# Streamed projection sums split by weight chunk and block, V of block 1 moved out of the stream, another order of loads and steps

**Trace summary.** One profiled execution on the slowest core, in us unless ns is written; L12 is line 12 of the kernel. 1 busy time (PEld: TensorE's weight loads), 2 busy tenths in 40 slices (PEclk: granted clock), 3 DMA queues, 4 the chain that ended last, 5 costly groups with the idle time before them and its releaser, 6 DMA issues.

```text
span 435.1 us, 10428 instructions; the slowest of 8 cores (430.3 to 435.1 us)
## 1 busy us (share of the span) xinstructions
PE 373.1 (86%) x3900; PEld 284.9 (65%) x3900; DVE 167.7 (39%) x239; ACT 181.7 (42%) x365; POOL 161.7 (37%) x188
## 2 busy tenths in 40 slices
PE   0496998646999999799979999799979999899883
PEld 0385844324778758685768768685768677776773
DVE  3500002974245526430646044612735052414622
ACT  0403026121562572627154543637262644535380
POOL 2648660357145135430360316130451226031624
PEclk9998999855999999999999999999989999999998
DMA  7999994447921422410152003310130002000112
GB/s 209 323 276 345 330 327 150 118 151 232 264 109 50 127 117 95 151 50 0 50 139 105 2 2 125 120 50 2 66 129 3 0 2 98 2 2 2 53 70 75
DMA packets 15985, 49.18 MB, mean 113 GB/s; under 512 B 1962, under 2 KB 4138, under 8 KB 15936
## 3 DMA queue, kind: packets, MB, share of 16 engines
q1 hardware_dynamic: 15936, 48.51, 34.9%
HBM read 40.11 MB, written 8.39 MB: 111 GB/s over the span
## 4 chain that ended last, share of the span: by engine, by line
PE 72%; ACT 7%; issue 6%; DVE 5%; DMA 5%; POOL 3%; SPq 1%; DVEq 0%; ACTq 0%; POOLq 0%
PE pr L717 43%; PE pr L727 6%; PE pr L604 5%; ACT ON L584 3%; DMA LDL<-ldownt 3%; DMA RING<-x 2%; PE ps L756 2%; PE po L784 2%; ACT UN L595 2%; PE pr L650 2%; PE pr L642 2%; PE pr L739 1%; PE pr L798 1%; PE po L772 1%; DVE YT L490 1%
## 5 line engine op out<-in xcount | busy, mean ns | idle before, releaser
L881 POOL TENSOR_TENSOR RING<-RING,SG 128x512 f32<-128x512 f32 x28 | 35.8, 1280 | 95.9 <-DVE SG L502 95.8
L467 DVE TENSOR_TENSOR SAB<-ps,MASKT 128x1024 bf16<-128x1024 f32 x32 | 39.1, 1223 | 75.7 <-PE ps L756 75.5
L717 PE MATMUL pr<-XNT,WF 128*128 128x256 bf16 x512 | 60.9, 280 | 5.6 <-DVE WF L457 5.6
L717 PEld LDWEIGHTS pr<-XNT,WF 128*128 128x128 bf16 x512 | 50.6, 100 | 14.3 <-issue 7.1
L595 ACT ACTIVATE UN<-pr,HALF 128x128 bf16<-128x128 bf16 x128 | 46.5, 471 | 18.5 <-PE pr L604 18.5
L717 PE MATMUL pr<-YT,WO 128*128 128x256 bf16 x448 | 53.1, 273 | 0.3 <-DVE YT L490 0.3
L490 DVE SCALAR_TENSOR_TENSOR YT<-TH,UN 128x1024 bf16<-128x1024 f32 x16 | 19.5, 1221 | 85.0 <-ACT UN L595 85.0
L717 PE MATMUL pr<-XNT,WQ 128*128 128x256 bf16 x384 | 48.1, 281 | 0.8 <-ACT XNT L521 0.8
L845 POOL TENSOR_SCALAR VEO<-MVO 128x1 f32<-128x1 f32 x16 | 5.2, 328 | 113.8 <-DVE MVO L421 113.8
L717 PEld LDWEIGHTS pr<-YT,WO 128*128 128x128 bf16 x448 | 42.1, 98 | 7.2 <-issue 1.7
L575 ACT ACTIVATE G<-pr,COLS 128x256 bf16<-128x256 f32 x64 | 26.9, 476 | 43.1 <-PE pr L717 43.1
(11 more groups left out here) (95 smaller groups left out, 515.1 us busy)
## 6 DMA issues: line engine op xcount, KB each, us to landing
RING<-x SPq DMA_DIRECT2D x16, 512.0 KB, 6.5
RING<-xt SPq DMA_DIRECT2D x16, 512.0 KB, 4.9
y<-RING SPq DMA_DIRECT2D x14, 512.0 KB, 2.7
RING<-wq SPq DMA_DIRECT2D x8, 512.0 KB, 11.0
RING<-wk SPq DMA_DIRECT2D x8, 512.0 KB, 14.8
RING<-wv SPq DMA_DIRECT2D x8, 512.0 KB, 14.1
RING<-wt SPq DMA_DIRECT2D x8, 512.0 KB, 10.8
RING<-wo SPq DMA_DIRECT2D x8, 512.0 KB, 5.0
```

The costliest lines, as they stand in the source:

```text
L467: dve.tensor_tensor(out=SAB[:, w * 1024:(w + 1) * 1024], in0=PS[:], in1=MASKT[:, w * 1024:(w + 1) * 1024], op=ALU.mult).then_inc(s_mk, 1)
L717: mm = pe.matmul(bank(st)[:, j * 256:(j + 1) * 256], WS[w][:, k * 1024 + oc * 128:k * 1024 + (oc + 1) * 128], src[:, k * 256:(k + 1) * 256 ...
L881: pool.tensor_tensor(out=acc, in0=acc, in1=SG[n % 2][:], op=ALU.add).then_inc(s_res, 1)
```

**Old kernel.**

- median of three runs: 436.02 us (435.55 to 437.63)
- the profiled execution: 436.95 us, span of its slowest core 435.1 us
- busy of that span: TensorE 373.1 us (86%), VectorE 167.7 (39%), ScalarE 181.7 (42%), GpSimd 161.7 (37%)
- loads and stores: 40.11 MB read, 8.39 MB written
- granted TensorE clock, mean of the core: 0.957
- chain of work that ended last: TensorE 72%, ScalarE 7%, issue 6%, VectorE 5%, DMA 5%, GpSimd 3%

**Reference program.**

```python
# x: (8, 2048, 1024); 16 heads of 64; chunks of 128 tokens; s: 16 decay rates
xn = layernorm(x)
q, k, v = silu(xn @ Wq), silu(xn @ Wk), silu(xn @ Wv)
# per head, chunk after chunk, with a running state kv (64 x 64):
#   o  = ((q_i @ k_i.T) * mask) @ v_i + lam_q * (q_i @ kv)
#   kv = lam_c * kv + (k_i * lam_k).T @ v_i
o    = layernorm(o) * gamma + beta
gate = sigmoid(xn @ Wg1 @ Wg2)
attn = (o * gate) @ Wo
Wl   = up_aux @ (lora_up @ (lora_down @ down_aux))
ffn  = silu(xn @ W.T + b + xn @ Wl.T)
out  = x + attn * ffn
```

**Patch.** The list of steps is made anew. A `stream` step, which summed one weight for both blocks, becomes sixteen steps `st`, one for each chunk k of the weight and block b; for Wq the first of them stand between the transposes of x. V of block 1 is no longer summed there: four plain units `V` stand between the steps of block 0's attention and the pieces of the ffn weight. The seven small loads (low-rank factors, gate weights, columns) and the four masks are issued behind the last chunk of Wv, small ones first; before, they stood behind Wq and behind Wk. The step `small` (their casts) comes behind the streams. The statistics of x tiles 4 and 5 come behind the last pieces of the ffn weight. In the later blocks the normalisation `no` of the first chunk stands two units earlier, that of the second, with its transposes and `y`, and the transposes of x some units earlier; the last block has a slightly other order. The matrix work and the bytes are the same.

```diff
--- before.py
+++ after.py
@@ -95,20 +95,20 @@
     if b == 1:
         at[2] += [("y", 1)]
     at[4] += [("qh", h)]
-    at[7] += [("no", g)]
+    at[5] += [("no", g)]
     at[after_o] += [("nt", g), ("s", h, 0)]
     at[after_o + 1] += [("s", h, 1), ("kt", h), ("y", g)]
-    at[after_o + 2] += [("qkv", h)]
-    at[after_o + 3] += [("sv", h), ("kvm", h), ("ost", h), ("kvd", h + 1)]
+    at[after_o + 2] += [("qkv", h), ("sv", h), ("kvm", h), ("ost", h), ("kvd", h + 1)]
     if t < NTILE:
         at[5] += [("xst", t)]
         at[6] += [("xn", t), ("xst", t + 1)]
         at[8] += [("xn", t + 1)]
-        at[max(after_f + 1, 14)] += [("xt", t)]
-        at[max(after_f + 2, 16)] += [("xt", t + 1)]
-    at[16] += [("no", h), ("qh", g + 2)]
-    at[17] += [("nt", h)]
-    at[18] += [("y", h)]
+        at[max(after_f + 1, 9)] += [("xt", t)]
+        at[max(after_f + 2, 12)] += [("xt", t + 1)]
+    last = max(after_o + 5, 13)
+    at[last] += [("no", h), ("qh", g + 2)]
+    at[last + 1] += [("nt", h)]
+    at[last + 3] += [("y", h)]
     s = list(at[-1])
     for i, u in enumerate(fill):
         s.append(u)
@@ -116,25 +116,32 @@
     return s
 
 
+def four(kind, b):
+    return [(kind, b, u) for u in range(4)]
+
+
 def make_steps():
 
-    s = [("xst", 0), ("xst", 1), ("xn", 0), ("xst", 2), ("xt", 0), ("xn", 1), ("xst", 3), ("xt", 1),
-         ("xn", 2), ("xt", 2), ("xn", 3), ("xt", 3)]
-    s += [("stream", WQ), ("small",), ("stream", WK), ("qh", 0), ("kvd", 0), ("stream", WV)]
-
-    s += [("lp", 0), ("lp", 1), ("t1", 0), ("s", 0, 0), ("lm", 0), ("lm", 1), ("gd", 0, 0),
-          ("s", 0, 1), ("kt", 0), ("gd", 0, 1), ("qkv", 0), ("wf", 0, 0), ("wf", 0, 1), ("sv", 0),
-          ("kvm", 0), ("ost", 0), ("kvd", 1), ("qh", 1), ("wf", 1, 0), ("wf", 1, 1), ("s", 1, 0),
-          ("wf", 2, 0), ("wf", 2, 1), ("wf", 3, 0), ("wf", 3, 1), ("s", 1, 1), ("kt", 1), ("no", 0),
-          ("wf", 4, 0), ("wf", 4, 1), ("nt", 0), ("qkv", 1), ("sv", 1), ("kvm", 1), ("ost", 1),
-          ("kvd", 2), ("qh", 2), ("y", 0), ("xst", 4), ("wf", 5, 0), ("wf", 5, 1), ("wf", 6, 0),
-          ("wf", 6, 1), ("xn", 4), ("xst", 5), ("wf", 7, 0), ("wf", 7, 1), ("xn", 5), ("F", 0, 0),
-          ("F", 0, 1), ("no", 1), ("F", 0, 2), ("F", 0, 3), ("xt", 4), ("xt", 5)]
+    s = [("xst", 0), ("xst", 1), ("xn", 0), ("xt", 0), ("xst", 2), ("xn", 1), ("xt", 1), ("xst", 3),
+         ("xn", 2), ("xn", 3)]
+
+    s += [("st", WQ, 0, 0), ("st", WQ, 1, 0), ("xt", 2), ("st", WQ, 2, 0), ("st", WQ, 3, 0),
+          ("xt", 3), ("st", WQ, 4, 0), ("st", WQ, 0, 1), ("st", WQ, 1, 1), ("st", WQ, 5, 0),
+          ("st", WQ, 2, 1), ("st", WQ, 3, 1), ("st", WQ, 6, 0), ("st", WQ, 4, 1), ("st", WQ, 5, 1),
+          ("st", WQ, 7, 0), ("st", WQ, 6, 1), ("st", WQ, 7, 1)]
+    for w, b in ((WK, 0), (WK, 1), (WV, 0)):
+        s += [("st", w, k, b) for k in range(8)]
+
+    s += [("small",), ("lp", 0), ("lp", 1), ("t1", 0), ("qh", 0), ("kvd", 0), ("s", 0, 0),
+          ("V", 1, 0), ("lm", 0), ("lm", 1), ("s", 0, 1), ("kt", 0), ("V", 1, 1), ("gd", 0, 0),
+          ("qkv", 0), ("sv", 0), ("kvm", 0), ("ost", 0), ("kvd", 1), ("qh", 1), ("wf", 0, 0),
+          ("wf", 0, 1), ("V", 1, 2), ("gd", 0, 1), ("wf", 1, 0), ("wf", 1, 1), ("V", 1, 3),
+          ("s", 1, 0), ("no", 0), ("wf", 2, 0), ("wf", 2, 1), ("wf", 3, 0), ("wf", 3, 1), ("s", 1, 1),
+          ("kt", 1), ("wf", 4, 0), ("wf", 4, 1), ("nt", 0), ("qkv", 1), ("sv", 1), ("kvm", 1),
+          ("ost", 1), ("kvd", 2), ("qh", 2), ("wf", 5, 0), ("wf", 5, 1), ("y", 0), ("wf", 6, 0),
+          ("wf", 6, 1), ("wf", 7, 0), ("wf", 7, 1), ("xst", 4), ("no", 1), ("xn", 4), ("F", 0, 0),
+          ("xst", 5), ("F", 0, 1), ("xn", 5), ("F", 0, 2), ("F", 0, 3), ("xt", 4), ("xt", 5)]
     s += [("cast", WO, k) for k in range(8)]
-
-    def four(kind, b):
-        return [(kind, b, u) for u in range(4)]
-
     s += block_steps(1, four("Q", 2) + four("K", 2) + four("O", 0) + four("F", 1) + four("V", 2))
     for b in range(2, NB - 1):
         s += block_steps(b, four("O", b - 1) + four("F", b) + four("Q", b + 1) + four("K", b + 1)
@@ -143,10 +150,10 @@
     b = NB - 1
     g, h = 2 * b, 2 * b + 1
     s += [("t1", b), ("s", g, 0), ("O", b - 1, 0), ("s", g, 1), ("kt", g), ("qkv", g), ("gd", b, 0),
-          ("O", b - 1, 1), ("gd", b, 1), ("sv", g), ("kvm", g), ("ost", g), ("qh", h), ("s", h, 0),
-          ("O", b - 1, 2), ("s", h, 1), ("no", g), ("O", b - 1, 3), ("F", b, 0), ("qkv", h),
-          ("sv", h), ("ost", h), ("nt", g), ("F", b, 1), ("y", g), ("F", b, 2), ("no", h),
-          ("OL", 0, 0), ("nt", h), ("F", b, 3), ("OL", 0, 1), ("y", h), ("OL", 1, 0), ("OL", 1, 1)]
+          ("O", b - 1, 1), ("gd", b, 1), ("sv", g), ("kvm", g), ("qh", h), ("ost", g), ("s", h, 0),
+          ("O", b - 1, 2), ("s", h, 1), ("O", b - 1, 3), ("no", g), ("F", b, 0), ("qkv", h),
+          ("sv", h), ("ost", h), ("nt", g), ("F", b, 1), ("F", b, 2), ("y", g), ("no", h),
+          ("F", b, 3), ("nt", h), ("OL", 0, 0), ("OL", 0, 1), ("y", h), ("OL", 1, 0), ("OL", 1, 1)]
     return s
 
 
@@ -315,7 +322,7 @@
     TURN = {u: n for n, u in enumerate(TURNS)}
     OTHER = {"xt": s_xte, "kt": s_ktm, "nt": s_un, "kvm": s_kv}
     SUM, EMPTIED = {}, {}
-    na, nd, nu = 24, 0, 24
+    na, nd, nu = 20, 0, 20
     for u in TURNS:
         if u[0] in OTHER:
             EMPTIED[u] = (OTHER[u[0]], u[1] + 1)
@@ -340,11 +347,11 @@
 
     def bank_free(u):
         n = TURN[u]
-        return EMPTIED[TURNS[n - 4]] if n >= 8 else (s_ua, (17, 18, 21, 22)[n % 4])
+        return EMPTIED[TURNS[n - 4]] if n >= 8 else (s_ua, (17, 18, 13, 14)[n % 4])
 
     def stored(kind, b, u):
 
-        if kind in "QKV" and b < 2:
+        if (kind in "QK" and b < 2) or (kind, b) == ("V", 0):
             return s_ua, 8 * "QKV".index(kind) + 4 * b + u + 1
         return EMPTIED[(kind, b, u)]
 
@@ -384,13 +391,12 @@
             else:
                 src = dws[e[1]][e[2] * 128:(e[2] + 1) * 128, :]
             sp.dma_start(out=RING[i][:], in_=src).then_inc(s_ring[i], 16)
-            if e == ("w", WK, 7):
-                for dst, src in ((MASKT, dmaskt), (LAMQB, dlamqb), (LAMKB, dlamkb), (LAMCB, dlamcb)):
-                    sp.dma_start(out=dst[:], in_=src).then_inc(s_m, 16)
-            if e == ("w", WQ, 7):
+            if e == ("w", WV, 7):
                 for dst, src in ((WG1L, dwg1), (WG2L, dwg2), (COLS, dcol), (DAUXL, ddaux),
                                  (UAUXL, duaux), (LUPL, dlup), (LDL, dldown)):
                     sp.dma_start(out=dst[:], in_=src).then_inc(s_c, 16)
+                for dst, src in ((MASKT, dmaskt), (LAMQB, dlamqb), (LAMKB, dlamkb), (LAMCB, dlamcb)):
+                    sp.dma_start(out=dst[:], in_=src).then_inc(s_m, 16)
         for e in LOADS[-NRING:]:
             if e[0] == "r" and e[1] < NB - 1:
                 store(e[1], e[2])
@@ -520,13 +526,12 @@
                 act.wait_ge(s_xt, t + 1)
                 act.activation(out=A(XNT[t // 2 % 2], 0, t % 2 * 128, [[256, 8], [1, 128]]),
                                in_=bank16(st), func=AF.Copy).then_inc(s_xte, 1)
-            elif kind == "stream":
-                w = st[1]
-                dst = (QT, KT, VO)[w]
-                for i in range(8):
-                    act.wait_ge(s_u, 8 * w + i + 1)
-                    act.activation(out=dst[i // 4][:, (i % 4) * 512:(i % 4 + 1) * 512],
-                                   in_=BANK[i], func=AF.Silu).then_inc(s_ua, 1)
+            elif kind == "st" and st[2] == 7:
+                w, b = st[1], st[3]
+                for u in range(4):
+                    act.wait_ge(s_u, 8 * w + 4 * b + u + 1)
+                    act.activation(out=(QT, KT, VO)[w][b][:, u * 512:(u + 1) * 512],
+                                   in_=BANK[4 * b + u], func=AF.Silu).then_inc(s_ua, 1)
             elif kind == "lp":
                 act.wait_ge(*summed(st))
                 act.activation(out=LPB[0:4, st[1] * 512:(st[1] + 1) * 512],
@@ -627,33 +632,29 @@
                 pe.wait_ge(*bank_free(st))
                 pe.wait_ge(s_no, g + 1)
                 transposes(st, lambda f: ON[:, f * 128:(f + 1) * 128]).then_inc(s_nt, 1)
-            elif kind == "stream":
-                w = st[1]
...
+            elif kind == "st":
+                w, k, b = st[1], st[2], st[3]
+                pe.wait_ge(*cast_done(w, k))
+                if k == 0 and w == WQ:
+                    pe.wait_ge(s_xte, 2 * b + 2)
+                for u in range(4):
+                    if k == 0 and w != WQ:
+                        pe.wait_ge(s_ua, 8 * (w - 1) + 4 * b + u + 1)
+                    if w == WV:
+                        c, n = u // 2, u % 2
+                        mm = pe.matmul(BANK[4 * b + u],
+                                       XNT[b][:, k * 256 + c * 128:k * 256 + (c + 1) * 128],
+                                       WS[w][:, k * 1024 + n * 512:k * 1024 + (n + 1) * 512],
+                                       start=(k == 0), stop=(k == 7))
+                    else:
```

(15 more changed lines are left out.)

**Effect.** Faster: a run takes 4.1% less time than it did.

The changed kernel takes 418.27 us (417.31 to 419.44) against 436.02 us (435.55 to 437.63) of the kernel before in the same comparison, a ratio of 0.9585 with a 95% interval of 0.9552 to 0.9618: about 18 us or 4.2% faster (17.8 us by these medians, 18.1 us by the ratio). Executions in which the cores of a die show a lower granted clock and take longer than the rest are left out of every comparison here. The forecast was 410 us in a range of 401 to 423.

What follows compares the result with a forecast made beforehand. Bounds: TensorE and loads at the head, a chain of small VectorE, ScalarE and GpSimd steps in block 0's attention, TensorE from 140 us. Sum: 436.0 - 10.6 + 3 - 8 - 10 = 410.4, about 410 us, range 401 to 423.

Steps and rivals of the forecast that it cites:

- V of block 1: In block 0's attention, 70 to 100 us: the moved 6.9 us of sums fit TensorE's idle time, charged 3 us.
- Blocks: Later blocks: transposes of the normalised output wait 14.3 us for ScalarE's ON; the new order saves 10 us.
- Head: Program start: 3.7 us of wait ahead of Wk and 6.9 us of V sums go; block 0's attention starts 10.6 us earlier.
- The new end of block 0's attention: Last stretch before the ffn sums: last ffn weight pieces go ahead of the statistics of x, 8 us less.
- The way to slower that was named: Late small loads hold back attention, 6.9 us add fully, later blocks gain 2 us waits, old ones stay: about 445 us; slower 0.04.

**Why it came out at 418 and not at 410.**

The main cause of the measured 18 us is one step in ScalarE's list. In each later block but the last the normalisation of the first chunk (ON) stands behind the sixth unit of plain sums instead of the eighth. Put back alone, it costs 11.0 us (429.3 against 418.3 us), as much as the whole order inside the blocks (429.8 us); moved alone in the kernel before, it brings 8.2 us (428.9 us). TensorE had waited there, up to 2.2 us at a time, at the transposes of ON, because ON came behind the stores of the ffn unit that TensorE had just finished. The chain of the kernel before shows it:

```profile
217.61 7.11 PE pr L717 x64
...
224.86 0.35 ACT G L575
...
225.59 1.22 ACT ON L584
...
226.94 0.91 PE pr L604 x8
```

ON waits for nothing but its turn: GpSimd finished the last of its factors at 219.4 us, 6.2 us before it started.

```profile
219.16 0.26 POOL L851 TENSOR_SCALAR RSO<-MVO,RSO 128x1 f32<-128x1 f32 x1 [0.18 <-POOL RSO L848]
```

With two units more between, the transposes find it done: waits for ON fell from 14.3 to 1.7 us. Behind such a wait the clock can fall too, as windows of the kernel before show right there (columns: stretch, length, PE, PEld, DVE, ACT, POOL busy, PEclk, DMA share, GB/s):

```profile
222.00:226.00 4.00, 2.71 (x25) 2.18 (x23) 0.96 (x2) 2.19 (x6) 2.63 (x3) 1.00 0.47 143
226.00:228.00 2.00, 1.06 (x14) 0.89 (x16) 1.25 (x3) 0.80 (x1) 0.27 (x2) 0.77 0.91 164
228.00:232.00 4.00, 4.00 (x40) 2.83 (x37) 1.43 (x2) 3.46 (x9) 0.52 (x1) 0.69 0.45 170
232.00:236.00 4.00, 4.00 (x54) 3.40 (x51) 3.48 (x4) 0.63 (x2) 0.00 (x0) 1.00 0.02 4
```

After the change the clock stays at 1.00, 2.4 GHz, on all cores from 140 to 390 us. The Trainium skill (TensorE: Matmul & The Clock Gate, the part on the clock gate) states in general that the engine is throttled by default and that activity releases it. The trace agrees with 0.69 behind the wait and 1.00 where TensorE is kept fed.

The main cause of the missing 8 us is V of block 1. The forecast took its sums out of the stream for 6.9 us and charged 3 us for them in the attention of block 0, a gain of 3.9 us; the move costs 3.7 us. With V alone put back into the stream the kernel took 414.6 us, about 22 us less than the kernel before, and all the other terms of the forecast come to 21.7 us (3.7 + 8 + 10). That these agree in sum is in part luck: in that kernel the attention starts 5.9 us earlier (not 3.7), the way from there to the ffn sums is 4.9 us shorter (not 8), and the rest 10.2 us shorter (forecast 10).

Point by point:

- **Blocks, forecast 10 us: right.** Measured 10.9 us from the first ffn sum to the end. The wait that the forecast named went, 12.6 of its 14.3 us; the size is in part luck, as two parts that it had not counted nearly cancel: 5.4 us of new waits for VectorE's masked scores, and the clock, which no longer falls. The chain of the kernel after shows one of the new waits:

```profile
217.66 0.69 DVE BSX L423
218.34 0.60 DVE BSX L424
...
219.21 1.24 DVE SAB L473
...
220.58 0.40 PE ps L757 x8
```

  TensorE now comes to the second half of the scores before VectorE, busy with the statistics of x, has masked the first.
- **Head, forecast 10.6 us: right in direction, too large, and wrong in its parts.** The attention starts 7.6 us earlier in the median core. Of the 10.6 us, 6.9 were V of block 1 leaving the stream and 3.7 a wait for the small weights ahead of Wk. V gave 1.7 of its 6.9 us: with V back in the stream the attention starts at 65.8 us against 64.1. The wait was not taken away but came back elsewhere: with the small loads behind Wv and V gone, all eight cores wait 3.4 to 6.9 us for the small weights ahead of the attention, a wait that V's sums would have covered in part.

  The other 5.9 of the 7.6 us come with V still in the stream, more than the 3.7 us that were read. These 3.7 us were the slowest core's wait, the largest of eight (the others waited 0.9 to 2.6 us). A second wait, of up to 2.3 us ahead of Wv, was not counted: there GpSimd's casts stood behind its first QH and KVD, which waited for the masks. Both waits are gone. With the loads and their casts alone put back, V staying out, the kernel took 418.6 us, so that their move is worth nothing there. What the loads, the place of QH and KVD, and the new split of the sums are each worth with V in the stream was not tried.

  In the changed kernel the loads as a whole bound the head: on its slowest core the DMA engines are 96 to 100% busy from 20 to 70 us, and in four of the five windows of 10 us they move 325 to 334 GB/s (281 in the other). The Trainium skill (DMA: Bandwidth & Descriptors, Bandwidth) gives about 358 GB/s as a core's share where both cores of a pair load; the trace stays 7 to 9% below in those four.
- **V of block 1, forecast 3 us of cost in the attention: too small.** All four units lie on the chain, where they take 7.6 us on the slowest core. With V back in the stream that stretch took 5.1 us less, and the kernel 414.6 us, so this part of the change costs 3.7 us. TensorE's idle time there in the kernel before, 13 of the 30 us from 70 to 100 us, was read as room for 6.9 us. But TensorE works through its list in order, and a unit of 1.9 us placed ahead of a small product delays the chain that hangs on the product, unless its wait is just then. That the units cost 5.1 and not 6.9 us goes with the clock: without them it is 0.70 from 66 to 100 us, with them 0.79 to 0.85; this was not tested apart.
- **The new end of block 0's attention, forecast 8 us: right in mechanism, too large.** Undone alone it cost 5.6 us. The pieces on the chain (QH, the statistics) had others beside them that came next in turn.
- **The way to slower that was named** came true in part: the small loads hold back the attention, 5.1 of V's 6.9 us are paid, and a new wait stands in most blocks. It failed on its last condition, that the old waits stay. Its price does not follow from its parts: 436.0 us, 6.9 us and 2 us in each of seven blocks make 456.9, not 445.

By stretches, that from the start of the attention to the ffn sums was forecast 5 us shorter (3 - 8) and is as long as before (28.4 and 28.6 us): 5.5 us gained by the order, 5.1 us spent on V. These 5 us and the 3 us too many for the head, less the 0.9 us that the blocks gave beyond the forecast, are about the 8 us between 410 and 418.

What stays open, beside the parts of the head: how much of the 11 us is waiting and how much is the clock is worked out from the rows (5.8 us of waits, 11.2 for ON less 5.4 for the masked scores, and 5 to 7 us of clock), not tested apart. That the order in which VectorE does the statistics of x makes the new waits for the masked scores is read from the chain and was not tried.

**What to carry to other kernels.**

A wait of the bottleneck engine on a step that itself waits for nothing but its turn is cheap to mend: move that step ahead in its engine's list by at least the time of the wait (here two units of 1.8 us for waits of 2.2 us), and count it once for each block. Idle time of an engine in a stretch that is a chain of small steps is not room for other work, if the engine works through a list in order (6.9 us put there cost 5.1 us here); a unit fits only where the engine's next step is not ready. Work that leaves a stretch can uncover a wait that it had hidden (V's 6.9 us gave 1.7 us, for the small loads were not there yet), so two moves that touch the same wait are not to be added. And a wait read on the slowest core should be looked up on the others before it is put into a sum, by what really ended it: on some cores the rows name a ScalarE store for a wait that ended with GpSimd's first cast of Wk.

**What the runs showed of the hardware.**

Behind waits for ON of no more than 2.2 us, between dense stretches, TensorE's clock fell in some of the blocks: over 140 to 390 us the granted clock was 0.98 to 0.99 on the cores of the kernel before, 0.97 to 0.98 with the normalisation step alone put back in the changed kernel, and 1.00 with it moved, on all eight cores. In the attention of block 0 the same showed the other way: with four units of V among the small products the clock from 66 to 100 us was 0.79 to 0.85, without them 0.70, so that taking 6.9 us of work out of the stretch saved 5.1 us.
